# Residual and second-layer weights within the first layer's last group, four result buffers, and the next input loaded in the second layer and normalized by GpSimd

## The chip, the cores and the metric

The kernel runs on one core of one Trainium2 chip. A core has TensorE (matrix products into PSUM), VectorE, ScalarE and GpSimd (which has no access to PSUM) and SyncE, here a queue that issues DMAs. The engines run side by side, each through its own program in order, and meet at semaphores. The metric is the device time of one execution in microseconds; the median of the runs counts. In the profile PE is TensorE, PEld its weight loads, DVE VectorE, ACT ScalarE, POOL GpSimd and SP SyncE; L233 is line 233 of the kernel before.

## What is computed

Two layers over x of shape (2, 1024, 512), two batches that don't touch each other except in one mean of the first layer's gate:

```python
x = L0_attn_hidden_states
xn = _layernorm(x)
s = _L0_attn_ref(xn, ...)          # 32 heads of 128, 8 key-value heads, band |i-j| < 128 masked out
g = _silu(_L0_ffn_ref(xn, ...))    # router over 128 slots, top 8, gate
x = x + s * g
xn = _layernorm(x)
s = _L1_attn_ref(xn, ...)          # 32 heads of 16, 8 key-value heads, causal
g = _silu(_L1_ffn_ref(xn, ...))    # one effective 512x512 weight and a bias
x = x + s * g
```

## The kernel before

The two batches run one after the other (the loop over b in every engine's block). 1024 rows are 8 tiles of 128; every float32 product is made of three reduced-precision ones, from a high part and a remainder of each operand (`hilo`, lines 230 to 235), so nearly every operand is first copied to a high part (`_hi`, ScalarE) and then subtracted to a low part (`_lo`, VectorE or GpSimd).

**Start of a batch.** ScalarE issues the load of x into `xn` (line 1170) when the batch before has finished its contexts, VectorE normalizes it tile by tile (line 1423), TensorE transposes each tile (line 781), ScalarE and VectorE write `xT_hi` and `xT_lo` (lines 1127, 1403). PSUM holds two tiles of it, and `xT_lo` of tile t frees its bank for tile t + 2. SyncE begins with a wait for both result buffers' stores (line 441) and then loads the first weights; ScalarE turns weight 0 into its high part behind tile 1 (line 1176), GpSimd makes the low part. The first matmul after the transposes is `lump(0)` (line 813). Then come the projections of the first group and the first layer's gate, whose silu g0 goes to a scratch in memory (line 473). It is kept as twice the silu, so that a factor 0.5 is due later.

**First layer.** A loop over 256 steps and a tail, to step 262 (`LAST`), written out by hand for each engine. A step is one head of one tile of rows; 32 steps are a group of four heads. In step t TensorE makes the scores of t, the product with v of a pair some steps back, and the transposes of the probabilities of step t - 2. VectorE's order in a step is the reciprocal of t - 1, the maximum of t, an output add if there is one, `oT_lo`, then `pT_lo` of t - 2 (lines 1550 to 1568); ScalarE scales t - 1, makes `pT_hi` of t - 2 and the exponent of t. Every fourth step TensorE makes an output projection `oproj(u)`, which VectorE adds to `acc` (`add_out`, line 1547), u = 56 to 63 in the last group, in steps 234 to 262. GpSimd rotates q and k and makes low parts of weights ahead of use; in the last group it has nothing left after step 235.

**Hand-over to the second layer.** SyncE loads x into `q1` and g0 into `gx` when the last q is ready (lines 487, 489), and the second layer's weights `w1_f` after the last output add (line 490). After that add VectorE makes, for four tiles at a time, x + 0.5 s g in `acc`, statistics and variance plus epsilon (lines 1577 to 1589), GpSimd the power to -0.5 (line 632); ScalarE and then GpSimd and VectorE split the weights (lines 1291, 636, 1591). Then `xn1(t)` normalizes a tile into `gx` (line 1623), and TensorE transposes it and makes the second layer's projections of tile t - 1 (lines 951 to 970).

**Second layer and result.** Attention with its own rings of PSUM banks, then `y_part`; VectorE makes each result tile from PSUM, `gx` and `acc` in two operations (lines 1711, 1714), and SyncE stores it (line 501). There are two buffers `y_sb`, so tile t waits for the store of tile t - 2 (line 1710):

```python
if t >= 2:
    dve.wait_ge(s[f"y_stored{t % 2}"], ONE + 8 * NT * b + 16 * (t // 2))
```

Memory is laid out by phases that share addresses: `phx` and its parts for the first layer, `phd` for the second; `p1` and `sumT` of the second layer lie on `xT_hi` and `xT_lo`.

Of the kernel before, what the change touches and what calls it, by code (L numbers as in the profile page):

```python
# [7 lines left out]
F = mybir.dt.float32  # L8
# [6 lines left out]
P = 128  # L15
# [19 lines left out]
VS = 32  # L35
SUM_AT = 16
NP1 = 2
ONE = 1


def build(nc, a, out):

    ctx = ExitStack()
    with ctx:
# [25 lines left out]
        with xts:  # L70
            xT_hi = sbuf(xts, "xT_hi", [P, EC, S], R)
            xT_lo = sbuf(xts, "xT_lo", [P, EC, S], R)
        p1 = sbuf(ctx, "p1", [P, 3, GQ, 512])
        sumT = sbuf(ctx, "sumT", [P, 2, S])
        acc = sbuf(ctx, "acc", [P, NT, E])
        psum = ctx.enter_context(nc.psum_tensor("psum", [P, 8, 512], F))
# [82 lines left out]
        with phd:  # L159


            q1 = sbuf(phd, "q1", [P, NT, E])
            gx = sbuf(phd, "gx", [P, NT, E])
            k1 = sbuf(phd, "k1", [P, NT, KV1 * D1])
            bias_b = sbuf(phd, "bias_b", [P, E])
            q_st = sbuf(phd, "q_st", [P, 2, NT, GQ, HS], R)
            k_st = sbuf(phd, "k_st", [P, 2, NT, 2, HS], R)
            v_st = sbuf(phd, "v_st", [P, NT, KV1, VS])
            ctxT = sbuf(phd, "ctxT", [P, EC, S])
            phc = ExitStack()  # L170
            with phc:
                w1_f = sbuf(phc, "w1_f", [P, EC, W1N + E])
                w1_hi = sbuf(phc, "w1_hi", [P, EC, W1N + E], R)
                w1_lo = sbuf(phc, "w1_lo", [P, EC, W1N + E], R)
                st1 = sbuf(phc, "st1", [P, NT, 6])
                mv1 = sbuf(phc, "mv1", [P, NT, 2])
                rs1 = sbuf(phc, "rs1", [P, NT])
                ra = sbuf(phc, "ra", [P, QK1])
                rb = sbuf(phc, "rb", [P, QK1])
                g_lin = sbuf(phc, "g_lin", [P, 2, E])  # L180
                g_exp = sbuf(phc, "g_exp", [P, 2, E])
            kT1 = sbuf(phd, "kT1", [P, 3, S], R)
            wo1 = sbuf(phd, "wo1", [P, EC, E])
            y_sb = sbuf(phd, "y_sb", [P, 2, E])
# [6 lines left out]
            o_st = sbuf(phd, "o_st", [P, 2, 512])  # L191

# [15 lines left out]
            "gx_loaded", "x1_stats", "x1_rstd", "w1_loaded0", "w1_loaded1", "w1_hi_done", "w1_lo_done", "qkv_psum",  # L208
# [4 lines left out]
            "nm_max", "sums_in", "recip1", "recip_out", "recip_spread", "y_ready", "y_stored0", "y_stored1",  # L213
# [5 lines left out]
            "sync": ("y_stored0", "y_stored1", "o_moved0", "o_moved1",),  # L219
# [114 lines left out]
        LAST = GQ * (NU - 1) + 10  # L334

# [80 lines left out]
        def _(sp):  # L416
# [21 lines left out]
            for b in range(B):  # L438

                for k in range(2):  # L440
                    sp.wait_ge(s[f"y_stored{k}"], ONE + 8 * NT * b)
# [54 lines left out]
                sp.dma_start(bias_b[:], a["bias1"].partition_broadcast(P)[:, 0, :]).then_inc(s["w1_loaded1"], 16)  # L496

                def store(t):

                    sp.wait_ge(s["y_ready"], ONE + NT * b + t + 1)  # L500
                    sp.dma_start(a["out3"][b, :, :].rearrange("(t p) e -> t p e", p=P)[t, :, :],
                                 y_sb[:, t % 2, :]).then_inc(s[f"y_stored{t % 2}"], 16)
# [38 lines left out]
            for k in range(2):  # L541
                sp.wait_ge(s[f"y_stored{k}"], ONE + 8 * NT * B)
# [4 lines left out]
        def _(pool):  # L547
# [26 lines left out]
            for b in range(B):  # L574
# [32 lines left out]

                split_lo(0)
# [21 lines left out]
                for h in range(2):  # L630
                    pool.wait_ge(s["x1_stats"], 2 * b + h + 1)
# [1157 lines left out]
```

## Time and profile before

| | |
|---|---|
| median of 3 runs | 3542.34 us (3541.32 to 3545.69) |
| profiled execution, its own time | 3540.04 us |
| its span, first to last instruction | 3538.3 us, mean granted clock 0.968 |
| TensorE busy | 3333.5 us, 94% of the span |
| VectorE, ScalarE, GpSimd busy | 2297.2, 2363.0 and 1256.0 us |
| chain that ended last, by engine | TensorE 83%, VectorE 5%, ScalarE 5%, issue 3%, GpSimd 2%, DMA 1% |

The share of busy time is a mean over stages with different limits: the long loops of the first layer, with TensorE always at work, and short stages between them in which it waits. A stage is read from its own stretch of the trace: the windows view gives each engine's busy time in it, the timeline which operation ran when and what ended the idle time before it. The spans of GpSimd's instructions are rough.

### The profile page before, as it was taken

Reading aid. Unit: us, or ns where it says so; the run is one execution under the profiler, and the core shown is the slowest. Engines: PE = TensorE matmul, PEld = TensorE weight load, DVE = VectorE, ACT = ScalarE, POOL = GpSimd, SP = SyncE. Lnnn points to the kernel's source line nnn. Section 1 sums busy time; section 2 is a strip of 40 time slices with the busy share of each in tenths; the row PEclk is TensorE's granted clock in tenths of the full one; section 3 lists DMA queues with packets and bytes.
Section 4 is the critical chain, followed back from the end, with each engine's and each line's share of the span. In section 5 each row is a group of like instructions: output and inputs, shape, how many; then the busy total and the mean of one; then the engine's idle time right before and its main releaser. Section 6 shows DMA issues by size and latency. Waiting matters only on the chain.

```text
span 3538.3 us, 57311 instructions
## 1 busy us (share of the span) xinstructions
PE 3333.5 (94%) x21024; PEld 2760.0 (78%) x21024; DVE 2297.2 (65%) x4837; ACT 2363.0 (67%) x4354; POOL 1256.0 (35%) x1431
## 2 busy tenths in 40 slices
PE   5899999999999997999879999999999999979998
PEld 3799999999999996744358999999999999966443
DVE  4666656666665676788456666666666656767883
ACT  2577777777777784177626777777777777823774
POOL 2543343434334321333225343433334342132431
PEclk8999999999999998799979999999999999987999
DMA  4211110111111010000022110111111110100001
GB/s 161 72 31 39 28 43 19 46 28 39 35 32 40 22 63 33 13 16 16 23 92 77 26 43 25 46 31 31 38 29 41 30 40 22 57 33 14 16 16 45
DMA packets 75959, 137.01 MB, mean 39 GB/s; under 512 B 14274, under 2 KB 14788, under 8 KB 75172
## 3 DMA queue, kind: packets, MB, share of 16 engines
q1 hardware_dynamic: 73316, 128.11, 13.0%
q10 hardware_dynamic: 2368, 5.24, 0.4%
q8 instruction: 171, 2.80, 0.3%
q14 instruction: 104, 0.85, 0.1%
HBM read 76.29 MB, written 9.83 MB: 24 GB/s over the span
## 4 chain that ended last, share of the span: by engine, by line
PE 83%; DVE 5%; ACT 5%; issue 3%; POOL 2%; DMA 1%; POOLq 0%; DVEq 0%; SPq 0%; ACTq 0%
PE psum L233 20%; PE psum L235 20%; PE psum L234 20%; PE psum L884 11%; PE psum L1036 4%; PE psum L1014 3%; ACT p L1320 3%; PE psum L995 2%; PE psum L1005 1%; PE psum L1049 1%; DVE nm L1661 1%; DVE junk L1658 1%; DVE xn L1491 0%; DMA pr_x<-in_x 0%; POOL k_st L652 0%
## 5 line engine op out<-in xcount | busy, mean ns | idle before, releaser
L1526 DVE TENSOR_TENSOR pT_lo<-psum,pT_hi 128x512 fp32r<-128x512 f32 (+1 forms) x1024 | 591.6, 619 | 484.4 <-ACT pT_hi L1242 477.4
L1234 ACT ACTIVATE probs<-probs,stat 128x896 f32<-128x896 f32 x512 | 535.7, 1046 | 203.6 <-DVE stat L1518 202.5
L1228 ACT ACTIVATE probs<-psum,stat 128x896 f32<-128x896 f32 x512 | 518.5, 1013 | 101.1 <-DVE stat L1512 100.8
L1512 DVE TENSOR_REDUCE stat<-psum 128x1 f32<-128x896 f32 x512 | 558.9, 1092 | 17.6
L1242 ACT ACTIVATE pT_hi<-psum 128x512 fp32r<-128x512 f32 (+1 forms) x1024 | 500.1, 544 | 65.5 <-PE psum L884 60.3
L233 PE MATMUL psum<-pT_hi,v_lo 128*128 128x256 f32 x1792 | 499.4, 279 | 7.6 <-issue 7.6
L235 PE MATMUL psum<-pT_hi,v_hi 128*128 128x256 f32 x1792 | 499.4, 279 | 0.0
L234 PE MATMUL psum<-pT_lo,v_hi 128*128 128x256 f32 x1792 | 498.1, 278 | 0.0
L884 PE MATMUL psum<-ident,probs 128*128 128x128 f32 x3584 | 475.4, 273 | 0.2
L605 POOL TENSOR_TENSOR qT_lo<-q_f,qT_hi 128x512 fp32r<-128x512 f32 x128 | 166.3, 1299 | 855.2 <-ACT qT_hi L1159 855.2
L233 PE MATMUL psum<-kT_hi,qT_lo 128*128 128x512 f32 (+1 forms) x1024 | 416.6, 407 | 13.3 <-ACT probs L1228 4.8
L884 PEld LDWEIGHTS psum<-ident,probs 128*128 128x128 f32 x3584 | 408.7, 141 | 19.9 <-issue 0.6
L1320 ACT ACTIVATE p<-psum 128x512 f32<-128x512 f32 (+3 forms) x768 | 323.4, 502 | 145.4 <-PE psum L1014 143.1
L235 PE MATMUL psum<-kT_hi,qT_hi 128*128 128x512 f32 (+1 forms) x1024 | 377.1, 368 | 0.0
L234 PE MATMUL psum<-kT_lo,qT_hi 128*128 128x512 f32 (+1 forms) x1024 | 374.4, 366 | 0.0
L233 PEld LDWEIGHTS psum<-pT_hi,v_lo 128*128 128x128 f32 x1792 | 337.0, 188 | 13.9 <-issue 9.0
L234 PEld LDWEIGHTS psum<-pT_lo,v_hi 128*128 128x128 f32 x1792 | 336.9, 188 | 4.9
L235 PEld LDWEIGHTS psum<-pT_hi,v_hi 128*128 128x128 f32 x1792 | 338.7, 189 | 0.0
L1014 PEld LDWEIGHTS psum<-qTb,kT 64*128 64x128 f32 x768 | 122.9, 188 | 231.2 <-ACT p L1320 156.3
L1014 PE MATMUL psum<-qTb,kT 64*128 64x512 f32 (+3 forms) x768 | 245.7, 403 | 44.3 <-ACT p L1320 42.6
L1005 PE MATMUL psum<-kT,qTa 64*128 64x512 f32 (+3 forms) x768 | 253.4, 448 | 6.1 <-DVE nm L1661 3.7
L1658 DVE CUSTOM_DVE_ANT_0 junk<-psum,mask_q 128x512 bf16<-128x512 f32 (+3 forms) x512 | 224.7, 485 | 23.7 <-PE psum L1005 23.3
(228 smaller groups left out, 6909.2 us busy)
## 6 DMA issues: line engine op xcount, KB each, us to landing
swp<-raw SPq DMA_DIRECT2D x320, 128.0 KB, 2.4
w_st<-in_wq SPq DMA_DIRECT2D x64, 256.0 KB, 2.7
w_st<-in_wo SPq DMA_DIRECT2D x64, 256.0 KB, 2.7
pr_x<-in_x SPq DMA_DIRECT2D x1, 4096.0 KB, 14.0
xn<-in_x ACTq DMA_DIRECT2D x2, 2048.0 KB, 9.3
w_st<-in_wk SPq DMA_DIRECT2D x16, 256.0 KB, 2.6
w_st<-in_wv SPq DMA_DIRECT2D x16, 256.0 KB, 2.6
g_scratch<-xn SPq DMA_DIRECT2D x2, 2048.0 KB, 7.4
```

The source lines that it names most:

```text
L233: pe.matmul(dst, ll, rh, start=start, stop=False)
L234: pe.matmul(dst, lh, rl, start=False, stop=False)
L235: return pe.matmul(dst, lh, rh, start=False, stop=stop)
L884: last = pe.matmul(psum[:, TA + i // 4, (i % 4) * P:(i % 4 + 1) * P], probs[:, t % 3, i * P:(i + 1) * P], ident[:], start=True, stop=True, ...
L1005: pe.matmul(psum[:, QM + n % NQM, 0:w], qTa[rows, p, i * P:(i + 1) * P], kT1[rows, g % 3, k0:k0 + w], start=True, stop=True).then_inc(s["q ...
L1014: pe.matmul(psum[:, KM + n % NKM, 0:w], kT1[rows, g % 3, i * P:(i + 1) * P], qTb[rows, 2 * (g % 2) + j // 2, q0:q0 + w], start=True, stop= ...
L1228: act.activation(probs[:, t % 3, :], psum[:, 2 * (t % 2):2 * (t % 2) + 2, :] .rearrange("p a n -> p (a n)")[:, 0:KEYS], ACT.Exp, bias=stat ...
L1234: act.activation(probs[:, t % 3, :], probs[:, t % 3, :], ACT.Copy, scale=stat[:, 2, t % 4:t % 4 + 1])\
L1242: act.activation(pT_hi[:, (t // 2) % 2, 4 * k:4 * k + n, (t % 2) * P:(t % 2 + 1) * P], psum[:, TA + k, 0:n * P].rearrange("p (k n) -> p k ...
L1320: act.activation(p1[:, c % 3, j, 0:w], psum[:, KM + n % NKM, 0:w], ACT.Exp).then_inc(s["km_exp"], 1)
L1512: dve.tensor_reduce(stat[:, 0, t % 4:t % 4 + 1], psum[:, 2 * (t % 2):2 * (t % 2) + 2, :] .rearrange("p a n -> p (a n)")[:, 0:KEYS], AX.X, ...
L1526: dve.tensor_tensor(pT_lo[dst], psum[:, TA + k, 0:n * P].rearrange("p (k n) -> p k n", k=n), pT_hi[dst].bitcast(F), ALU.subtract).then_inc ...
```

## The change

- **Memory.** `x_s` and `g_s` (x and g0 of tiles 0 to 6) lie on `xT_hi` and `xT_lo`, which are free when the last q and k are made; `x_last` and `g_last` hold tile 7. `w1_f` and `w1_lo` share one place, and the second layer's other buffers move behind it, with four buffers `y_sb` instead of two.
- **SyncE.** The loads of x, g0 and the second layer's weights go out when the last q, k and weight of the first layer are ready; only the bias stays behind the last output add. At the start of a batch the wait for the stores moves behind the loads of weights 0 and 1.
- **GpSimd.** In the last group it makes the residual of tiles 0 to 6 (multiply, add), each after its output add, and all of the weights' split, in eight pieces (cast, subtraction); the powers are taken in four parts. At the start of a batch it normalizes the eight tiles of `xn`.
- **VectorE.** Statistics of tiles 0 to 6 in steps 244, 245, 246, 249, 252, 256 and 260, normalizing of tiles 0 to 5 in steps 257, 258, 259 and 261, tile 6 behind the loop, and only tile 7's residual after the last add. It no longer normalizes `xn` or splits `w1`.
- **ScalarE.** No split of `w1`; the evacuation of the second layer's `xT` waits for seven tiles' statistics. The load of the next batch's x goes out when the second layer's projections are done. The factor 0.5 is applied to v as it leaves PSUM.
- **TensorE.** At the start of a batch its transposes no longer wait for all results.

```diff
+            x_s = sbuf(xgs, "x_s", [P, NT - 1, E])
+            g_s = sbuf(xgs, "g_s", [P, NT - 1, E])
...
+        STATS_AT = {NS - 12: 0, NS - 11: 1, NS - 10: 2, NS - 7: 3, NS - 4: 4, NS: 5, NS + 4: 6}
+        XN_AT = {NS + 1: (0, 1), NS + 2: (2, 3), NS + 3: (4,), NS + 5: (5,)}
...
@@ sync @@
-                for k in range(2):
-                    sp.wait_ge(s[f"y_stored{k}"], ONE + 8 * NT * b)
...
+                sp.wait_ge(s["ctx_ready"], ONE + NQ1 * b)
                 load_item(0)
                 load_item(1)
+                for k in range(NY):
+                    sp.wait_ge(s[f"y_stored{k}"], ONE + 4 * NT * b)
...
                 sp.wait_ge(s["q_ready"], NQ * (b + 1))
-                sp.dma_start(q1[:], xb).then_inc(s["xx_loaded"], 16)
+                sp.wait_ge(s["k_ready"], 2 * KV0 * (b + 1))
+                sp.wait_ge(s["w_ready"], NI * (b + 1))
                 sp.wait_ge(s["g0_stored"], 16 * (b + 1))
-                sp.dma_start(gx[:], g0b).then_inc(s["gx_loaded"], 16)
-                sp.wait_ge(s["oproj_evac"], NU * (b + 1))
+                sp.dma_start(g_s[:], g0b[:, 0:NT - 1, :]).then_inc(s["gx_loaded"], 16)
+                sp.dma_start(x_s[:], xb[:, 0:NT - 1, :]).then_inc(s["xx_loaded"], 16)
                 for h in range(2):
                     cs = slice(2 * h, 2 * h + 2)
                     sp.dma_start(w1_f[:, cs, 0:W1N], a["w_qkv1"][:, cs, :]).then_inc(s[f"w1_loaded{h}"], 16)
...
-                sp.dma_start(bias_b[:], a["bias1"].partition_broadcast(P)[:, 0, :]).then_inc(s["w1_loaded1"], 16)
+                sp.dma_start(g_last[:], g0b[:, NT - 1, :]).then_inc(s["gx_loaded"], 16)
+                sp.dma_start(x_last[:], xb[:, NT - 1, :]).then_inc(s["xx_loaded"], 16)
+                sp.wait_ge(s["oproj_evac"], NU * (b + 1))
+                sp.dma_start(bias_b[:], a["bias1"].partition_broadcast(P)[:, 0, :]).then_inc(s["bias_loaded"], 16)
@@ gpsimd @@
+                for t in range(NT):
+                    n = NT * b + t
+                    pool.tensor_scalar(xn[:, t, :], xn[:, t, :], mv0[:, n, 0:1], rstd0[:, n:n + 1], ALU.subtract, ALU.mult)\
+                        .then_inc(s["xn_ready"], 1)
                 split_lo(0)
...
+                def residual(t):
+
+                    pool.wait_ge(s["oproj_evac"], NU * (b + 1) - NT + t + 1)
+                    pool.tensor_tensor(acc[:, t, :], acc[:, t, :], g_s[:, t, :], ALU.mult).then_inc(s["x1_mul"], 1)
+                    pool.wait_ge(s["x1_mul"], (NT - 1) * b + t + 1)
+                    pool.tensor_tensor(acc[:, t, :], acc[:, t, :], x_s[:, t, :], ALU.add).then_inc(s["x1_sum"], 1)
+
+                def w1_split(n):
...
+                    pool.tensor_copy(w1_hi[:, c, cols], w1_f[:, c, cols]).then_inc(s["w1_hi_done"], 1)
+                    pool.wait_ge(s["w1_hi_done"], 8 * b + n + 1)
+                    pool.tensor_tensor(w1_lo[:, c, cols], w1_f[:, c, cols], w1_hi[:, c, cols].bitcast(F), ALU.subtract)\
+                        .then_inc(s["w1_lo_done"], 1)
...
+                pool.wait_ge(s["gx_loaded"], 32 * (b + 1))
+                pool.wait_ge(s["xx_loaded"], 32 * (b + 1))
+                residual(0)
+                residual(1)
+                residual(2)
+                for n in range(3):
+                    w1_split(n)
+                residual(3)
+                w1_split(3)
+                w1_split(4)
+                rstd1(0, 4)
+                residual(4)
+                w1_split(5)
+                w1_split(6)
+                residual(5)
+                w1_split(7)
+                rstd1(4, 6)
+                residual(6)
+                rstd1(6, 7)
+                rstd1(7, 8)
@@ scalar @@
-                                       psum[:, M if f % 2 == 0 else O, :].rearrange("p (k n) -> p k n", k=2), ACT.Copy)\
+                                       psum[:, M if f % 2 == 0 else O, :].rearrange("p (k n) -> p k n", k=2), ACT.Copy, scale=0.5)\
...
+                act.wait_ge(s["x1_stats"], NT * (b + 1) - 1)
                 for t in range(NT + 1):
                     if t < NT:
                         hi_of(t, 2 * NT * b + NT)
...
                 act.wait_ge(s["ffn_done"], NT * (b + 1))
+                if b + 1 < B:
+                    load_x(b + 1)
@@ vector @@
+                def stats1(t):
+
+                    dve.bn_stats(st1[:, t, :], acc[:, t, :])
+                    dve.drain()
+                    dve.bn_aggr(mv1[:, t, :], st1[:, t, :])
+                    dve.drain()
+                    dve.tensor_scalar(rs1[:, t:t + 1], mv1[:, t, 1:2], LN_EPS, None, ALU.add).then_inc(s["x1_stats"], 1)
...
+                    if t in STATS_AT:
+                        dve.wait_ge(s["x1_sum"], (NT - 1) * b + STATS_AT[t] + 1)
+                        stats1(STATS_AT[t])
+                    for n in XN_AT.get(t, ()):
+                        xn1(n)
+
+
+                dve.drain()
+                xn1(NT - 2)
+                lo_of(0, 2 * NT * b + NT)
+                end = acc[:, NT - 1, :]
...
+                dve.tensor_tensor(end, end, g_last[:], ALU.mult)
+                dve.drain()
...
+                dve.tensor_tensor(end, end, x_last[:], ALU.add)
+                dve.drain()
+                stats1(NT - 1)
...
-                    if t >= 2:
-                        dve.wait_ge(s[f"y_stored{t % 2}"], ONE + 8 * NT * b + 16 * (t // 2))
-                    dve.scalar_tensor_tensor(y_sb[:, t % 2, :], psum[:, QM + t % YT, :], 0.5, gx[:, t, :],
+                    if t >= NY:
+                        dve.wait_ge(s[f"y_stored{t % NY}"], ONE + 4 * NT * b + 16 * (t // NY))
+                    dve.scalar_tensor_tensor(y_sb[:, t % NY, :], psum[:, QM + t % YT, :], 0.5, gx[:, t, :],
```

## Rows read from the trace of the kernel before

**Rows 1.** The page, section 2: TensorE's busy tenths in 40 slices of the span.

```profile
PE   5899999999999997999879999999999999979998
```

**Rows 2.** Windows: length, each engine's busy us (instructions), granted clock, DMA share, GB/s.

```profile
1376.85:1401.47 24.62, 1.94 (x8) 1.60 (x9) 22.50 (x28) 5.87 (x4) 13.52 (x3) 0.60 0.34 117
...
1401.47:1410.55 9.08, 9.08 (x37) 7.48 (x38) 3.39 (x8) 0.00 (x0) 0.00 (x0) 0.76 0.00 0
...
1410.55:1417.92 7.37, 7.37 (x42) 6.33 (x41) 4.60 (x11) 1.12 (x2) 4.02 (x19) 1.00 0.01 2
...
1784.90:1808.55 23.65, 8.53 (x34) 5.87 (x33) 13.26 (x24) 7.28 (x12) 6.41 (x4) 0.57 0.61 215
...
3147.83:3157.50 9.67, 9.67 (x37) 7.97 (x38) 3.42 (x8) 0.00 (x0) 0.00 (x0) 0.71 0.01 2
```

**Rows 3.** Timeline, VectorE, first hand-over: start, us, line, operation, [idle before].

```profile
1373.34 0.42 DVE L1532 TENSOR_TENSOR oT_lo<-psum,oT_hi 128x256 fp32r<-128x256 f32 x1 [3.19 <-ACT oT_hi L1250]
...
1376.88 0.69 DVE L1547 TENSOR_TENSOR acc<-psum,acc 128x512 f32<-128x512 f32 x1 [3.11 <-PE psum L235]
...
1382.40 2.47 DVE L1584 BATCH_NORM_STATS2 st<-acc 128x6 f32<-128x512 f32 x4
...
1385.40 0.17 DVE L1589 TENSOR_SCALAR rs<-mv 128x4 f32<-128x4 f32 x1
...
1393.20 2.39 DVE L1589 TENSOR_SCALAR rs<-mv 128x4 f32<-128x4 f32 x1
...
1400.63 0.69 DVE L1403 TENSOR_TENSOR xT_lo<-psum,xT_hi 128x512 fp32r<-128x512 f32 x1 [1.40 <-ACT xT_hi L1127]
...
1401.24 0.54 DVE L1623 TENSOR_SCALAR gx<-acc,mv,rs 128x512 f32<-128x512 f32 x1
```

**Rows 4.** Timeline, GpSimd, first hand-over.

```profile
1388.62 6.95 POOL L636 TENSOR_TENSOR w_lo<-w_f,w_hi 128x2560 fp32r<-128x2560 f32 x1
...
1395.67 3.60 POOL L632 TENSOR_TENSOR rs<-rs,minus_half 128x4 f32<-128x4 f32 x1
```

**Rows 5.** Windows, in the tail of the first batch's loop.

```profile
1359.00:1366.00 7.00, 5.36 (x30) 5.02 (x30) 2.14 (x6) 3.39 (x8) 0.00 (x0) 0.76 0.00 0
```

**Rows 6.** Timeline, VectorE, end of step 244 and start of step 245.

```profile
1314.86 1.16 DVE L1526 TENSOR_TENSOR pT_lo<-psum,pT_hi 128x512 fp32r<-128x512 f32 x2
...
1316.23 0.16 DVE L1518 RECIPROCAL stat<-stat 128x1 f32<-128x1 f32 x1 [0.21 <-ACT probs L1228]
```

**Rows 7.** Groups by form, GpSimd: busy us, mean ns, idle before.

```profile
L605 POOL TENSOR_TENSOR qT_lo<-q_f,qT_hi 128x512 fp32r<-128x512 f32 x128 | 166.3, 1299 | 855.2 <-ACT qT_hi L1159 855.2
...
L665 POOL CAST q_st<-q 128x512 fp32r<-128x512 f32 x24 | 14.0, 614 | 0.0
```

**Rows 8.** DMA issues between 1280 and 1300: KB each, us to landing.

```profile
gx<-g_scratch SPq DMA_DIRECT2D x1, 2048.0 KB, 13.7
```

**Rows 9.** Timelines, change of batch: GpSimd, VectorE, SyncE, ScalarE.

```profile
1765.83 0.67 POOL L680 TENSOR_SCALAR_AFFINE_SELECT p<-p 128x512 f32<-128x512 f32 x1 [2.25 <-ACT p L1320]
...
1790.72 0.69 DVE L1711 SCALAR_TENSOR_TENSOR y_sb<-psum,gx 128x512 f32<-128x512 f32 x1 [5.52 <-DMA out<-y_sb]
...
1795.93 0.34 SPq L450 DMA_DIRECT2D w_st<-in_wk  x1
...
1798.66 0.63 ACT L1147 ACTIVATE wkv_hi<-w_st 128x512 fp32r<-128x512 f32 x1 [1.31 <-DMA w_st<-in_wk]
```

**Rows 10.** Timelines, start of the first batch: ScalarE, TensorE.

```profile
48.51 0.63 ACT L1147 ACTIVATE wkv_hi<-w_st 128x512 fp32r<-128x512 f32 x1 [3.70 <-DMA w_st<-in_wk]
...
60.29 0.79 PE L233 MATMUL psum<-xT_hi,wkv_lo 128*128 128x512 f32 x1 [1.41 <-DVE xT_lo L1403]
```

**Rows 11.** Timeline, VectorE, end of the second batch.

```profile
3532.95 0.69 DVE L1711 SCALAR_TENSOR_TENSOR y_sb<-psum,gx 128x512 f32<-128x512 f32 x1 [0.77 <-DMA out<-y_sb]
```

**Rows 12.** Timeline, VectorE at 1861; tile y_sb (duration min/median/max, first and last start).

```profile
1861.16 1.12 DVE L1491 SCALAR_TENSOR_TENSOR xn<-ex_a,xn 128x512 f32<-128x512 f32 x1
...
L1714 DVE TENSOR_TENSOR y_sb<-y_sb,acc x16: 692/693/693, 1765.3 to 3535.1; 128x512 f32<-128x512 f32 x16
```

More of the change, by code:

```diff
@@ L38 @@
 ONE = 1
+NY = 4
 def build(nc, a, out):
@@ L72, in build @@
             xT_lo = sbuf(xts, "xT_lo", [P, EC, S], R)
+        xgs = ExitStack()
+        with xgs:
+            x_s = sbuf(xgs, "x_s", [P, NT - 1, E])
+            g_s = sbuf(xgs, "g_s", [P, NT - 1, E])
         p1 = sbuf(ctx, "p1", [P, 3, GQ, 512])
@@ L75, in build @@
         acc = sbuf(ctx, "acc", [P, NT, E])
+        st1 = sbuf(ctx, "st1", [P, NT, 6])
+        mv1 = sbuf(ctx, "mv1", [P, NT, 2])
+        rs1 = sbuf(ctx, "rs1", [P, NT])
         psum = ctx.enter_context(nc.psum_tensor("psum", [P, 8, 512], F))
@@ L159, in build @@
         with phd:
[L162 to L169, printed above, removed]
             phc = ExitStack()
             with phc:
-                w1_f = sbuf(phc, "w1_f", [P, EC, W1N + E])
                 w1_hi = sbuf(phc, "w1_hi", [P, EC, W1N + E], R)
+                phf = ExitStack()
+                with phf:
+                    w1_f = sbuf(phf, "w1_f", [P, EC, W1N + E])
                 w1_lo = sbuf(phc, "w1_lo", [P, EC, W1N + E], R)
[L175 to L181, printed above, removed]
+                x_last = sbuf(phc, "x_last", [P, E])
+                g_last = sbuf(phc, "g_last", [P, E])
             kT1 = sbuf(phd, "kT1", [P, 3, S], R)
             wo1 = sbuf(phd, "wo1", [P, EC, E])
-            y_sb = sbuf(phd, "y_sb", [P, 2, E])
             qTa = sbuf(phd, "qTa", [P, NP1, S], R)
@@ L191, in build @@
             o_st = sbuf(phd, "o_st", [P, 2, 512])
+            y_sb = sbuf(phd, "y_sb", [P, NY, E])
+            gx = sbuf(phd, "gx", [P, NT, E])
+            q1 = sbuf(phd, "q1", [P, NT, E])
+            k1 = sbuf(phd, "k1", [P, NT, KV1 * D1])
+            bias_b = sbuf(phd, "bias_b", [P, E])
+            q_st = sbuf(phd, "q_st", [P, 2, NT, GQ, HS], R)
+            k_st = sbuf(phd, "k_st", [P, 2, NT, 2, HS], R)
+            v_st = sbuf(phd, "v_st", [P, NT, KV1, VS])
+            ctxT = sbuf(phd, "ctxT", [P, EC, S])
+            ra = sbuf(phd, "ra", [P, QK1])
+            rb = sbuf(phd, "rb", [P, QK1])
+            g_lin = sbuf(phd, "g_lin", [P, 2, E])
+            g_exp = sbuf(phd, "g_exp", [P, 2, E])
         s = {n: sem(n) for n in (
@@ L540, in _ @@
                     store(t)
-            for k in range(2):
-                sp.wait_ge(s[f"y_stored{k}"], ONE + 8 * NT * B)
+            for k in range(NY):
+                sp.wait_ge(s[f"y_stored{k}"], ONE + 4 * NT * B)
             sp.wait_ge(s["g0_stored"], 16 * B)
@@ L773, in _ @@
             for b in range(B):
-                pe.wait_ge(s["y_ready"], ONE + NT * b)
+                need(pe, "km_exp", NKR * b)
                 def transposed(t, src, base):
@@ L1286, in _ @@
                         w_hi(n)
-                for h in range(2):
-                    act.wait_ge(s[f"w1_loaded{h}"], (32 + 16 * h) * (b + 1))
-                    act.activation(w1_hi[:, 2 * h:2 * h + 2, :], w1_f[:, 2 * h:2 * h + 2, :], ACT.Copy)\
-                        .then_inc(s["w1_hi_done"], 1)
+                act.wait_ge(s["x1_stats"], NT * (b + 1) - 1)
                 for t in range(NT + 1):
```

94 lines of the change are left out of this document (37 added, 57 removed).

## The prediction

> **What bounds the kernel now.** The page's slices come first [rows 1]: through the body of each first layer TensorE is busy without a gap, and only a few slices fall below nine tenths: the start, the two places where the first layer of a batch hands over to the second, and the change of batch. The windows view of these places [rows 2] shows what there is to gain. Between the last output projection and the first matmul of the second layer's projections 24.62 us pass in which TensorE works 1.94 us (eight transposes) and VectorE 22.50; the second batch repeats this within 0.01 us. The first tile behind it takes 9.08 us at a granted clock of 0.76 (9.67 at 0.71 in the second batch), where the next takes 7.37 at 1.00. At the change of batch 23.65 us pass with TensorE at 8.53. The change is worth what it takes out of these places, less what it lays on the engines beside TensorE in the last group.
>
> **Hand-over, twice.** Today the last add ends at E = 1376.88 + 0.69 = 1377.57 [rows 3], and the first projection matmul starts where the first window ends, at 1401.47 [rows 2]: E + 23.9. Between lie, in series, two rounds of residual and statistics for four tiles each, a wait of VectorE for GpSimd, a split of the weights and the first transposes. The change puts the residual of tiles 0 to 6 on GpSimd, their statistics on VectorE inside the loop, and the weights' load and split into the last group. What is late next? Tile 6: its statistics stand in step 260 behind the last pair's oT_lo, which ends at 1373.34 + 0.42 [rows 3], so they end near 1374.9. GpSimd's power takes 3.60 us on a 128x4 tile [rows 4]; I take 3.3 for one column: 1378.2 = E + 0.6. Then normalizing tile 6, 0.54, and xT_lo of tile 0, 0.69 [rows 3], give E + 1.9; with semaphores I take E + 2.3. ScalarE's evacuation of tile 0, which now waits for the statistics of tile 6, and TensorE's first transposes fit beside the power. Tile 7's residual, statistics and power (0.69 twice, 1.1 and 3.3) end some 8 us after E, and TensorE needs tile 7 only seven tiles of 7.37 later; the bias, now loaded alone behind E, is first read after one tile. Gain 23.9 - 2.3 = **21.6 us a batch**; bounds 20 (a power of 3.6 and a blocked scalar operation) and 22.4 (no wait for the power).
>
> **The clock behind it.** The first tile loses 9.08 - 7.37 = 1.7 us and 9.67 - 7.37 = 2.3 us today [rows 2]. After the change TensorE stops for under 1 us, transposes, and stops some 1.4 us more. In the loop's tail 1.64 us without TensorE in 7.00 came with a granted clock of 0.76, so part of it at 1.2 instead of 2.4 GHz [rows 5]: it can go either way, from 0 to 4.0 us for both batches. I take half, **2.0**.
>
> **What the last group must carry.** SyncE: eight DMAs (two of 1.75 MB, four of weights with 2.5 MB together, two of 0.25 MB) go out at about 1284, when the last q is ready; today two of 2 MB go there, the second landing 13.7 us after its issue [rows 8]. SyncE's queue is otherwise empty until the last add, so nothing is passed. At that rate 6.5 MB are in by about 1306. GpSimd, idle in this stretch, waits for all of it and then pays 2 x 1.30 = 2.6 us for a residual tile, and for an eighth of the weights a cast and a subtraction of 640 columns, 1.25 x (0.614 + 1.30) = 2.4 [rows 7]. Tile 0 is done by 1309; VectorE asks for it at the end of step 244, about 1316 [rows 6]. The eight pieces, behind waits for output projections, end about 1358, before the tail; a wait there holds up only pieces and later residuals.
>
> VectorE pays 2.47 / 4 for a tile's statistics, 0.17 for the scalar operation behind them [rows 3], and an aggregate and drains: about 1.1 us, seven times; normalizing costs 0.54 a tile. It does not set the time, but it sits in the loop: the reciprocal of step 245 waits only 0.21 us for ScalarE's exponent [rows 6]. Behind the statistics queue that reciprocal, then ScalarE's scaling and exponent, then TensorE's scores. TensorE holds other work for part of a step, and each fourth step has an output projection of 12 matmuls (2.7 us, by the columns of the 7.37) in which the loop catches up. Steps 244 to 246 stand together and cost 3.3 us, with a projection only in 246. Also, a scalar operation of VectorE that starts while GpSimd runs waits until GpSimd is done: 2.39 us instead of 0.17, ending with GpSimd's subtraction of 6.95 [rows 3, 4]. The statistics end with such an operation, and GpSimd is splitting weights from 1314 to 1321, so up to 1.6 us more for two of them. Bounds 0 and 3 us a batch; I take a loss of **1.0**, nearer to zero as the projection follows at once. The normalizing lies in the tail, where VectorE idles. The factor 0.5 moves into v's evacuation, with the same instructions and operands: nothing.
>
> **Change of batch.** Today result 6 waits 5.52 us, from 1785.20, for a store that shares the DMA engines with the 2 MB input; the first weight load goes out at 1795.93, when all stores have landed, ScalarE takes it at 1798.66 [rows 9], and the first matmul starts at 1808.55, the end of the window [rows 2]. With four buffers results 6 and 7 follow at 1.4 us each: 1788.0. The input is loaded in the second layer (one issue on ScalarE's queue, some 0.4 us, hidden by its wait for the q stacks) and normalized by GpSimd behind its last mask at 1766.5 [rows 9], eight operations between 0.614 (its cast) and 1.30 us (two inputs) [rows 7]; I take 0.65, as they have one input. It is done between 1772 and 1777. The weight: issued behind store 7, at 1788.8, usable 2.7 us later [rows 9] at 1791.5; ScalarE copies it in 0.63, and being in order evacuates tile 2 only then. Three pairs of tiles need evacuation 0.6, xT_lo 0.69 and the next pair's transposes 1.0, less the first transposes, plus what shows of three copies, and semaphores: 7.4 us. First matmul near 1799.5, **9.0** earlier; bounds 7 and 10.5. SyncE's wait for the stores now holds up the cosine tables and the weights from the third on, needed later than that.
>
> **Start.** Weight 0 comes no earlier (its load waits for another DMA), and ScalarE copies it at 48.51; the first matmul starts at 60.29 [rows 10]. With the tiles normalized by GpSimd, the chain of the last paragraph gives 48.51 + 0.63 + 7.5 = 56.7: **3.6**, bounds 2 (GpSimd at 1.30 an operation, so late with the first split) and 4.5. **End.** Result 6's wait of 0.77 us goes [rows 11]: **0.8**.
>
> Sum: 2 x 21.6 + 2.0 - 2 x 1.0 + 9.0 + 3.6 + 0.8 = 56.6 us. The profiled execution took 3540.04, its span 3538.3; less 56.6 it is 3483.4. The median shown is 2.3 above that execution, so the forecast is **3485.7**.
>
> **Rivals.** (a) The statistics throttle the loop: steps 244 to 252 lose 5 us in each batch instead of 1.0. For it speaks the 0.21 us [rows 6]; against it, the projection steps. 3485.7 + 2 x 4 = 3493.7. (b) GpSimd's normalizing collides with results 0 to 3 at the end of batch 0. The row: an operation of VectorE with two SBUF inputs took 1.12 us while GpSimd worked; the adds of the results, of the same size, take 0.69 today, with GpSimd nearly idle [rows 12]. If three adds wait 1.3 each, result 3 comes 4 us late, TensorE's projections of tiles 4 to 7, which reuse the banks, start late, and with some 0.6 us of slack 3.4 of the 9.0 go: 3489.1. The Trainium skill's "SBUF — State Buffer", section "SBUF: two separate sides", calls this an exclusive lock on a port pair, held for a whole instruction, against two-input VectorE operations too. By that rule the adds wait for whole GpSimd operations; the row agrees with a delay, not with its full size. (c) The change does not do what it says: TensorE finds its weights or tile 0 late at the hand-over, 5 us twice: 3495.7. (d) Slower: GpSimd waits for the last of the eight loads before its first residual, and VectorE for GpSimd in step 244, with the whole loop behind it. This costs nothing up to a landing at 1313 and then one for one; 56.6 us are gone when the loads land 28 us later, at 1341, in both batches. At 35 us late: 3542.3 + 2 x 7 = 3556. The 13.7 us for 4 MB [rows 8] speak against it.
>
> **How the numbers follow.** Forecast 0.70, (a) 0.16, (b) 0.05, (c) 0.06, (d) 0.03. The bounds of the terms, not all at one end, give 3477 to 3493 for the forecast; with (a) and (c) the range is 3477 to 3499. About 0.2% (7 us) is what a measurement of this kernel can tell from no change. Faster 0.96: all but (d) and a little; same 0.01; slower 0.03.
>
> **What would show it.** Right: the first projection matmul within 3 us of the last add; a last group within 2 us of its old length; the first matmul of batch 1 some 15 us behind the last of batch 0; the first of batch 0 near 56.7. Wrong: stops of TensorE at steps 245 to 249 with VectorE's statistics in the chain (a); result adds above 0.69 us (b); GpSimd's power or weights in the chain behind the last add for over 1 us (c); GpSimd's residual in it at 1316 (d).

## The result and the profile after

The changed kernel took 3500.6 us (median of 3497.69 to 3505.07), the kernel before in the same runs 3543.1: a ratio of 0.9881, 95% interval 0.9864 to 0.9898. That is 42.5 us faster; 56.6 were forecast, and the median lies 1.6 us above the upper end of the range. Profiled, the two executions took 3540.04 and 3497.69 us, 42.3 apart.

The table puts the start (or end) of the same instruction in three traces side by side; each trace is one execution. The last column is the changed kernel with 224 unused bytes, an experiment below. "Gain" is what the stretch from the mark above took less than in the kernel before.

| mark, us from the start of the span | before | after | gain | forecast | after + 224 B | gain |
|---|---|---|---|---|---|---|
| first scores reduced, batch 0 | 123.64 | 124.04 | -0.4 | 3.6 | 122.72 | 0.9 |
| step 240 | 1297.83 | 1303.69 | -5.5 | 0 | 1297.02 | -0.1 |
| end of the last add (E) | 1377.57 | 1383.47 | 0.0 | -1.0 | 1376.71 | 0.0 |
| first score matmul, second layer | 1467.67 | 1451.93 | 21.6 | 22.6 | 1443.22 | 23.6 |
| end of the last output matmul | 1784.92 | 1770.64 | -1.5 | 0 | 1762.54 | -2.1 |
| first scores reduced, batch 1 | 1871.53 | 1847.32 | 9.9 | 9.0 | 1838.81 | 10.4 |
| step 240 | 3045.77 | 3026.99 | -5.4 | 0 | 3013.10 | -0.1 |
| end of the last add (E) | 3123.93 | 3106.34 | -1.2 | -1.0 | 3092.44 | -1.2 |
| first score matmul, second layer | 3214.86 | 3173.56 | 23.7 | 22.6 | 3159.25 | 24.1 |
| end of the last output matmul | 3531.89 | 3490.03 | 0.6 | 0 | 3475.94 | 0.3 |
| end of the span | 3538.28 | 3495.96 | 0.5 | 0.8 | 3481.86 | 0.5 |

(The clock's 2.0 stands with the two hand-overs. The first matmul comes at 60.46 and 60.45 in the last two kernels; their first scores differ by more, so the first line is uncertain by about a microsecond.) Two lines hold the error: the loops lost 10.9 us in all that were in no term, and the start gained nothing. The page of the changed kernel shows neither; it shows what was meant to go, the low slices of [rows 1] at the two hand-overs (a 7 in each). What is left under nine tenths is the start, the change of batch and the end:

```profile
PE   5899999999999999999889999999999999999998
```

**The hand-over.** The windows of the changed kernel (length; busy us of PE, PEld, DVE, ACT, POOL; granted clock; DMA share; GB/s), to be read beside [rows 2]:

```profile
1382.75:1385.74 2.99, 1.09 (x8) 0.88 (x9) 2.07 (x4) 1.08 (x2) 0.00 (x0) 1.00 0.22 73
1385.74:1394.72 8.98, 8.98 (x41) 7.43 (x41) 5.63 (x13) 0.00 (x0) 0.67 (x2) 0.81 0.01 5
1394.72:1402.15 7.43, 7.43 (x43) 6.30 (x42) 4.58 (x10) 1.12 (x2) 4.03 (x20) 1.00 0.01 3
1770.64:1784.85 14.21, 6.44 (x34) 4.77 (x31) 8.20 (x14) 6.95 (x12) 6.10 (x4) 0.66 0.62 203
3105.62:3108.62 3.00, 1.10 (x9) 0.89 (x9) 2.08 (x4) 1.08 (x2) 0.00 (x0) 1.00 0.30 66
3108.62:3116.04 7.42, 7.42 (x41) 6.29 (x41) 5.63 (x13) 0.00 (x0) 0.67 (x2) 1.00 0.04 11
```

From the end of the last output projection to the first projection matmul 2.99 and 3.00 us pass instead of 24.62. Timeline of the first of them:

```profile
1380.84 0.79 POOL L673 TENSOR_TENSOR rs<-rs,minus_half 128x1 f32<-128x1 f32 x1 [3.25 <-DVE rs L1607]
...
1382.78 0.69 DVE L1598 TENSOR_TENSOR acc<-psum,acc 128x512 f32<-128x512 f32 x1 [1.56 <-PE psum L244]
...
1383.52 1.09 PE L836 MATMUL psum<-ident,gx 128*128 128x128 f32 x8 [0.78 <-DVE acc L1598]
1383.56 0.55 DVE L1613 TENSOR_SCALAR gx<-acc,mv,rs 128x512 f32<-128x512 f32 x1
1384.28 1.08 ACT L1186 ACTIVATE xT_hi<-psum 128x512 fp32r<-128x512 f32 x2 [5.06 <-PE psum L836]
1384.90 0.69 DVE L1462 TENSOR_TENSOR xT_lo<-psum,xT_hi 128x512 fp32r<-128x512 f32 x1 [0.80 <-ACT xT_hi L1186]
```

GpSimd's power ends before E; what is left behind E is the chain of transposes, evacuation (the copy out of PSUM) and xT_lo.

**The loop.** Windows from step 72 to step 132 of batch 0, kernel before and then changed kernel:

```profile
481.17:766.51 285.34, 285.34 (x1821) 259.90 (x1820) 187.19 (x350) 220.01 (x386) 114.91 (x91) 1.00 0.14 35
```

```profile
482.98:769.98 287.00, 287.00 (x1821) 260.46 (x1820) 187.25 (x349) 220.29 (x386) 115.06 (x91) 1.00 0.13 35
```

The same 1821 matmuls, TensorE busy for the whole of both, the clock at 1.00 in both, and 1.66 us more. So no wait has been added: the matmuls themselves take longer.

**The start.** Timeline of the changed kernel, to be read beside [rows 10]:

```profile
38.16 16.51 POOL L629 TENSOR_SCALAR xn<-xn,mv,rstd 128x512 f32<-128x512 f32 x8 [9.03 <-DMA xn<-in_x]
...
54.64 1.28 POOL L599 TENSOR_TENSOR wkv_lo<-w_st,wkv_hi 128x512 fp32r<-128x512 f32 x1
...
55.95 5.07 SPq L460 DMA_DIRECT2D w_st<-in_wq  x3
...
58.57 0.63 ACT L1206 ACTIVATE wq_hi<-w_st 128x512 fp32r<-128x512 f32 x1 [3.89 <-DMA w_st<-in_wq]
59.10 0.58 ACT L1186 ACTIVATE xT_hi<-psum 128x512 fp32r<-128x512 f32 x1
...
60.46 0.79 PE L242 MATMUL psum<-xT_hi,wkv_lo 128*128 128x512 f32 x1 [4.61 <-DVE xT_lo L1462]
```

GpSimd normalizes at 2.06 us a tile, so the first weight split starts at 54.64, the next weight is loaded behind it, ScalarE waits for that weight in order, and the last tile's evacuation stands behind ScalarE's copy. The first matmul comes at 60.46, as before.

### The profile page after: what moved, and what is told of

It reads as the page before. It is cut to its first block, busy times and chain, and to the rows that moved or that the text cites. A ratio compares the mean times of both kernels' runs of the same rounds, so it can differ in the third digit from the quotient of the medians.

```text
span 3496.0 us, 57407 instructions
## 1 busy us (share of the span) xinstructions
PE 3340.6 (96%) x21024; PEld 2756.1 (79%) x21024; DVE 2264.2 (65%) x4823; ACT 2353.8 (67%) x4350; POOL 1339.0 (38%) x1509
## 4 chain that ended last, share of the span: by engine, by line
PE 84%; ACT 5%; DVE 4%; issue 3%; POOL 2%; DMA 1%; POOLq 0%; DVEq 0%; SPq 0%; ACTq 0%
PE psum L242 20%; PE psum L244 20%; PE psum L243 20%; PE psum L940 11%; PE psum L1092 4%; PE psum L1070 3%; ACT p L1379 3%; PE psum L1051 2%; PE psum L1061 1%; PE psum L1105 1%; DVE nm L1715 1%; DVE junk L1712 1%; POOL xn L629 0%; DVE xn L1542 0%; DMA pr_x<-in_x 0%
## 5 line engine op out<-in xcount | busy, mean ns | idle before, releaser
L612 POOL TENSOR_TENSOR q_f<-raw,cosT 128x512 f32<-128x512 f32 x128 | 166.8, 1303 | 200.9 <-ACT raw L1212 191.5
```

## The experiments

Two theories carried the first four runs. **S**: the change also moved st1, mv1 and rs1, which the diff ahead of the prediction does not show; they now lie ahead of the weights, keys, queries, probabilities and values of the first layer (xT stays where it was), 192 + 64 + 32 = 288 bytes a partition, and where tiles begin sets how long matmuls take. **G**: GpSimd's price ate the start.

**224 and 32 unused bytes.**

```diff
         rs1 = sbuf(ctx, "rs1", [P, NT])
+        pad = sbuf(ctx, "pad", [P, 56])
```

> The changed kernel with 224 unused bytes per partition behind rs1, so a shift of 512 bytes: every tile of the first layer begins at the same place modulo 512 bytes as in the kernel before. Theory S: the drift goes whatever the period is up to 512 bytes, about 3490, and each group of four steps takes what it took before (20.77 instead of 20.93 us, 18.54 instead of 18.70). Theory V: nothing changes, 3500 within 2 us.

Measured 3485.2 us, ratio 0.9836 [0.9823, 0.9850]. The same 60 steps:

```profile
480.31:765.64 285.33, 285.33 (x1821) 259.89 (x1820) 187.22 (x350) 220.16 (x386) 114.91 (x91) 1.00 0.13 35
```

The 1.66 us are gone, and with them the drift of both loops (table). With 8 instead of 56 floats:

> The changed kernel with 32 unused bytes per partition behind rs1, nothing else. The statistics tiles st1, mv1 and rs1 now lie ahead of everything that the first layer uses and shift it by 288 bytes: its tiles begin at 32 modulo 64 bytes where they began at 0 before. In the trace of the changed kernel TensorE's loop falls behind by 5.5 us in each batch, in small steps at the projections and the value products. Theory S (start addresses): with 320 bytes of shift the tiles begin at 0 modulo 64 again, the drift of 10.9 us goes, 3500.6 - 10.9 = about 3490. Theory V (the factor 0.5 in v's evacuation, or the longer program): nothing changes, 3500 within 2 us. If the period that counts is longer than 64 bytes, something between or beyond.

Measured 3493.2 [0.9844, 0.9871], 285.96 us for the 60 steps: part of it is gone. A shift by a multiple of 64 bytes (320) is not enough.

**The layout without the change.**

```diff
         acc = sbuf(ctx, "acc", [P, NT, E])
+        pad = sbuf(ctx, "pad", [P, 72])
```

> The kernel before with 288 unused bytes per partition behind acc, nothing else: the first layer's tiles begin where they begin in the changed kernel, and nothing of the change is in it. Theory S: slower by the drift and by nothing else, 3543 + 10.9 = 3554, with 20.93 us for the groups of four steps that took 20.77. Theory V: 3543 within 2 us.

Measured 3553.1, ratio 1.0028 [1.0017, 1.0038]: slower by 10.2 us with nothing of the change in it.

```profile
482.28:769.29 287.01, 287.01 (x1821) 260.47 (x1820) 187.31 (x350) 220.08 (x386) 114.96 (x91) 1.00 0.13 34
```

That is the changed kernel's 287.00: the shift by itself makes the drift, and S stands so far. v's factor 0.5, which this version lacks and the one with 224 bytes has, costs nothing, as forecast.

**GpSimd normalizes half of batch 0.**

```diff
-                for t in range(NT):
+                for t in range(0, NT, 2 if b == 0 else 1):
...
+                if b == 0:
+                    dve.wait_ge(s["x_loaded"], 16)
+                    xn_odd(1)
+                    xn_odd(3)
```

> The changed kernel, in which in batch 0 GpSimd normalizes only the even four tiles and VectorE the odd four. In the changed kernel GpSimd's eight operations take 16.51 us, 2.06 each, and the first weight split, behind them on its queue, begins at 54.64 instead of 49.22, so that the second weight is loaded late and ScalarE, in order, holds the last tile for it. Theory G (that price is why the start gained nothing): GpSimd is done near 46.4, before the first weight, and the first matmul starts near 57 as the prediction had it, 3.5 us earlier than 60.46: about 3497. Rival: the first matmul still waits for the chain of transposes and evacuations, or for the DMA of the weight, and stays at 60 within 0.5 us: 3500.

Measured 3496.7 [0.9857, 0.9884], 3.9 less than the changed kernel; the intervals overlap, so it is the trace that decides.

```profile
38.44 8.71 POOL L629 TENSOR_SCALAR xn<-xn,mv,rstd 128x512 f32<-128x512 f32 x4 [9.15 <-DMA xn<-in_x]
...
56.19 0.80 PE L242 MATMUL psum<-xT_hi,wkv_lo 128*128 128x512 f32 x1 [1.56 <-DVE xT_lo L1465]
```

The first matmul, forecast at 56.7, comes at 56.19 once GpSimd has half as much to do. In the four versions with this edit it came between 56.19 and 57.98, in the changed kernel and the four that only pad it between 59.99 and 60.50. G stands.

**Both repairs**, the two diffs together.

> Both repairs at once: 224 unused bytes behind rs1 (first run of this kind: 3485.2) and the odd tiles of batch 0 normalized by VectorE (first matmul at 56.19 instead of 60.46). If the two are independent, as both theories hold, the gains add: 3485.2 - 4.0 = 3481. Rival: the earlier start is taken back by the granted clock of the prologue's stretch, 3485.

Measured 3483.9 [0.9819, 0.9849], the lowest of all versions; but only 1.3 us under the version with 224 bytes alone, which these runs cannot tell from it: that the two gains add is not shown. The first matmul came at 57.98 here, and the first scores were reduced at 121.58, 1.1 us earlier than with the 224 bytes alone.

**What GpSimd's 2.06 us are made of.** Two versions leave parts of the operation out.

```diff
-mv0[:, n, 0:1], rstd0[:, n:n + 1], ALU.subtract, ALU.mult)
+mv0[:, n, 0:1], None, ALU.subtract)
```

> The changed kernel with GpSimd's normalizing cut to one operation: it subtracts the mean and leaves the multiplication by the reciprocal deviation out, so what follows is computed from other numbers. It tells what the 2.06 us of the full operation are made of. If the two scalars by pointer or the two arithmetic steps cost, about half, 1.0 us; if it is the operation's kind with any scalar by pointer, 2.06 again; if the rule of thumb of the prediction (one input, no more than 1.30) holds for one step, 0.6 to 1.3. The start follows: at 1.0 an operation GpSimd is done by 46.5 and the first matmul comes near 57.

```diff
-mv0[:, n, 0:1], rstd0[:, n:n + 1], ALU.subtract, ALU.mult)
+0.0, 1.0, ALU.subtract, ALU.mult)
```

> The changed kernel with both steps of GpSimd's normalizing kept, but with the constants 0 and 1 instead of the two scalars by pointer, so that the input is left unnormalized. If the pointers cost, 0.6 to 1.3 us an operation and a first matmul near 57; if the two arithmetic steps cost, 2.06 again and the first matmul at 60.4.

The tile view of xn on GpSimd (duration ns min/median/max, first and last start) of the changed kernel, of the first of the two and of the second:

```profile
L629 POOL TENSOR_SCALAR xn<-xn,mv,rstd x16: 2070/2080/2162, 38.2 to 1766.7; 128x512 f32<-128x512 f32 x16
```

```profile
L629 POOL TENSOR_SCALAR xn<-xn,mv x16: 1560/1567/2092, 38.2 to 1762.4; 128x512 f32<-128x512 f32 x16
```

```profile
L629 POOL TENSOR_SCALAR xn<-xn x16: 1916/1917/2188, 38.5 to 1762.0; 128x512 f32<-128x512 f32 x16
```

Neither expectation holds as it stands: one step with one pointer takes 1.57 us, the second step with its own pointer adds 0.51, and two constants in place of the two pointers save 0.16. So this kind of operation is above GpSimd's two-input subtraction of 1.30 [rows 7] even with one step. The start follows the price: the first matmul came at 60.46 with 2.08 us an operation, at 59.46 with 1.92 and at 57.49 with 1.57 (one run each of the last two).

**Which places count.** Four runs moved tiles in other ways. All of the kernel before, by 288 bytes:

```diff
+        pad = sbuf(ctx, "pad", [P, 72])
         ident = sbuf(ctx, "ident", [P, P])
```

> The kernel before with 288 unused bytes ahead of its first tile, so that every tile moves by the same amount, xT and the accumulator too. With 288 bytes behind acc, where xT stands still, it took 3553.1. Theory S2 (distance between the two tiles of a matmul): all distances are as in the kernel before, 3543 within 2 us. Theory S1 (each tile's own start): now xT is off as well, 3553 or more.

Measured 3541.8, ratio 0.9998 [0.9988, 1.0007]: moving every tile by these 288 bytes costs nothing, moving some of them against the others does. Then the changed kernel with 104 and with 24 floats of padding:

> The changed kernel with 416 unused bytes behind rs1: a shift of 704, so that the first layer's tiles begin at 0 modulo 512 bytes (in the kernel before at 320, in the changed kernel at 96). Theory S1 (a tile should begin at a high power of two by itself): at least as good as the kernel before's addresses, 3485 or less, and the projections' matmuls below the 389 ns that most of them take in the kernel before. Theory S2 (what counts is the distance between the two tiles that a matmul reads, here the weights and xT, which stands still at 320): some of the drift comes back, 3488 to 3501.

> The changed kernel with 96 unused bytes behind rs1: a shift of 384, so that tiles begin where they do in the kernel before modulo 128 bytes, but not modulo 256 or 512 (192 instead of 320). If the period that counts is 128 bytes, no drift: groups of four steps of 20.77 and 18.54 us as in the kernel before, about 3485. If it is longer, some drift: between 3486 and 3500.

3489.7 [0.9833, 0.9866] and 3498.4 (one run, a shift by 3 x 128 bytes): 128 bytes are no period. The first of them has the projections at other durations. Groups by form (busy us, mean ns), steps 72 to 132, of the changed kernel, with 224 bytes, and with 416. The records of successive matmuls overlap, so a mean is longer than the time from one start to the next. The kernel before has the same 392, 392 and 391 as the version with 224 bytes, and 278 for its value products:

```profile
L243 PE MATMUL psum<-xT_lo,wq_hi 128*128 128x512 f32 x60 | 23.8, 396 | 0.0
L244 PE MATMUL psum<-xT_hi,wq_hi 128*128 128x512 f32 x60 | 23.8, 396 | 0.0
L242 PE MATMUL psum<-xT_hi,wq_lo 128*128 128x512 f32 x60 | 23.7, 396 | 0.0
```

```profile
L244 PE MATMUL psum<-xT_lo,wq_hi 128*128 128x512 f32 x60 | 23.5, 392 | 0.0
L243 PE MATMUL psum<-xT_hi,wq_lo 128*128 128x512 f32 x60 | 23.5, 392 | 0.0
L245 PE MATMUL psum<-xT_hi,wq_hi 128*128 128x512 f32 x60 | 23.4, 391 | 0.0
```

```profile
L245 PE MATMUL psum<-xT_hi,wq_hi 128*128 128x512 f32 x60 | 23.7, 394 | 0.0
L244 PE MATMUL psum<-xT_lo,wq_hi 128*128 128x512 f32 x60 | 23.5, 392 | 0.0
L243 PE MATMUL psum<-xT_hi,wq_lo 128*128 128x512 f32 x60 | 23.3, 388 | 0.0
```

From the last I made a theory of pairs. In the version with both repairs I moved the high halves of the weights alone (diff), then as a control the low halves alone:

```diff
+            pad_a = sbuf(phx, "pad_a", [P, 48])
             wq_hi = ...
+            wkv_hi = ...
+            pad_b = sbuf(phx, "pad_b", [P, 80])
             wq_lo = ...
-            wkv_hi = ...
             wkv_lo = ...
```

> The version with both repairs, and the projection weights laid out anew: first both high halves, 192 bytes further on modulo 512 than in the kernel before, then both low halves at their old place modulo 512. Theory S2 in its narrow form: a matmul takes longer by the distance between the tile that it moves (xT) and the weights that are loaded meanwhile, which are those of the next matmul. With all tiles 192 bytes further on the three projection matmuls took 388, 392 and 394 ns, at the old distance 392, 392 and 391; the first of them moves xT while a high half is loaded, the last while a low half is. So high halves moved and low halves not: 388, 392 and 391, 4 ns less for each of 640 triples, 2.6 us: 3483.9 - 2.6 = about 3481. Rival (the weights that a matmul itself works with count): the first keeps 392 and the last has 394, 1.4 us more.

> The control to the run before: the low halves 192 bytes further on, the high halves at their old place modulo 512. Narrow form of S2: the last of three matmuls, during which a low half is loaded, has 394 ns, the first keeps 392: some 2 us slower than the version with both repairs, 3486. Rival (own weights): the first has 388 and the last 391, faster by 2.6.

Measured 3492.8 [0.9844, 0.9877] and 3486.2 (one run). In the order wq_lo, xT_lo, wq_hi the three matmuls took 394, 394 and 396 ns, and 395, 391 and 393 in the control: the pair theory and its rival both fall. Two more runs on the kernel before asked which tiles matter. xT, and with it p1, sumT and acc, which lie between the two pads:

```diff
+        pad_a = sbuf(ctx, "pad_a", [P, 72])
         xts = ExitStack()
...
         acc = sbuf(ctx, "acc", [P, NT, E])
+        pad_b = sbuf(ctx, "pad_b", [P, 56])
```

> The kernel before with 288 unused bytes ahead of xT and 224 behind acc, so that xT lies 288 bytes further on and every first-layer tile 512, which is its old place by the earlier run with 224 bytes. If the pair that counts is xT and the weights: the three projection matmuls leave their 392, 392 and 391 ns for 393 to 397, and the value products, which read no xT, keep 278. If the weights count against other tiles, or by themselves, all keep their durations and the loop takes what it took in the kernel before.

```profile
L235 PE MATMUL psum<-pT_hi,v_lo 128*128 128x256 f32 x210 | 58.4, 278 | 0.0
...
L235 PE MATMUL psum<-xT_hi,wq_lo 128*128 128x512 f32 x60 | 23.8, 396 | 0.0
L237 PE MATMUL psum<-xT_hi,wq_hi 128*128 128x512 f32 x60 | 23.6, 394 | 0.0
L236 PE MATMUL psum<-xT_lo,wq_hi 128*128 128x512 f32 x60 | 23.6, 393 | 0.0
```

The projections change and the value products do not (3550.0, one run). But two of the output projections, which read no xT, change too: wo_lo with oT_hi takes 393 ns instead of 392, wo_hi with oT_lo 392 instead of 390. VectorE adds into acc in this loop, so the run does not show xT alone. And the probabilities, values and output weights, with xT, weights, keys and queries left where they were:

```diff
+                pad = sbuf(phb, "pad", [P, 72])
                 probs = sbuf(phb, "probs", [P, 3, KEYS])
```

> The kernel before with 288 unused bytes ahead of probs: probabilities, their transposes, values and output weights move together, the projection weights, keys and queries stay. If only the two operands of a matmul count, which keep their distance in every product of these tiles, nothing changes: value products 278 ns, projections 392, 392 and 391. If the value products take 279 as in the changed kernel, they depend on a tile that is not their operand, for one the weights that are loaded while they run.

```profile
L234 PE MATMUL psum<-pT_hi,v_lo 128*128 128x256 f32 x210 | 58.6, 279 | 0.0
...
L235 PE MATMUL psum<-xT_lo,wq_hi 128*128 128x512 f32 x60 | 23.8, 397 | 0.0
L234 PE MATMUL psum<-xT_hi,wq_lo 128*128 128x512 f32 x60 | 23.7, 396 | 0.0
L236 PE MATMUL psum<-xT_hi,wq_hi 128*128 128x512 f32 x60 | 23.4, 390 | 0.0
```

3557.3 (one run), the slowest of all, and two of three projections are 4 to 5 ns longer although neither of their operands has moved. So the place of tiles that a matmul does not read counts too. Two reasons offer themselves: the weights loaded meanwhile, or the tiles that other engines read and write. The trace speaks against both. From the start of the product of xT_lo and wq_hi to the next start, the kernel before needs 236, 231, 227 and 227 ns in the four places that this product has in a projection, this run 240, 236, 236 and 231, in all fifteen projections of the 60 steps within a nanosecond. The weights loaded in that time are wq_hi, which has not moved. And twice, here from 560.33 to 560.97 and from 713.14 to 713.78, VectorE, ScalarE and GpSimd are at 0.00 us and the DMA share at 0.00 around it: 230 and 231 ns, against 227 at the same places in the kernel before. So neither accounts for it there, and how the layout acts stays open.

## Why the prediction was right and wrong

**The hand-over: right, 21.63 against 21.6**, in both batches: the first matmul starts 2.27 us behind E, 2.3 was forecast. Its make-up was wrong: I had GpSimd's power at 3.3 us, from the 3.60 of [rows 4]; it took 0.79, and off the path. I put the transposes and ScalarE's evacuation beside the power; they are the path. That the 2.3 came out is luck; it was a small part of the 23.9. The 3.60 looks like a wait that was read as a price. Beside that power VectorE made a subtraction with both inputs in SBUF, in the kernel before:

```profile
1395.51 2.81 DVE L1591 TENSOR_TENSOR w_lo<-w_f,w_hi 128x2560 fp32r<-128x2560 f32 x1
```

The power ended 0.95 us behind it, the other power of that hand-over (3.00 us) 0.88 us behind another such operation, and the same in batch 1. In the changed kernel no power ran beside one, and a 128x4 power took 1.04 us. No run tests this.

**The clock: right in sum, by luck.** First tile 8.98 us at 0.81 in batch 0 and 7.42 at 1.00 in batch 1; both hand-overs together gave 45.3, with 45.2 forecast. From the first projection matmul to the first score matmul batch 0 took 66.19 us where it took 66.20, batch 1 64.94 where it took 67.03: all of the 2.0 came in one batch. The half was a choice between nothing and all, and with 224 bytes both batches met no low clock there (64.23 and 64.53). The reading behind it was also off: 9.08 and 9.67 are windows of 37 matmuls, 7.37 is one of 42; for 40 and 41 matmuls it is 9.43 and 9.99, so nearer 4.7 than 4.0 us were at stake. The second layer, with no term, lost 1.5 us in batch 0 and gained 0.6 in batch 1; in batch 0 a second stretch at a granted clock of 0.50, that is 1.2 GHz, came from 1536.2 to 1539.4, where the kernel before had one such stretch, behind the projections. The kernel before with 288 unused bytes had a second one too (0.50 from 1713.0 to 1719.8), so it does not take the change to bring it.

**The last group: right, 1.2 us in batch 1 against 1.0**; in batch 0 the loop's tail no longer met the low clock of [rows 5], which hid it. (The kernel before with 288 unused bytes did not meet it either, at 1.00 from 1364 to 1371.) From the maximum of step 244 to that of step 248 17.23 and 16.91 us pass where 15.53 passed in both batches; the next four steps give 0.15 and 0.19 back. The statistics hold up the reciprocal as described:

```profile
1325.72 0.68 DVE L1603 BATCH_NORM_STATS2 st<-acc 128x6 f32<-128x512 f32 x1
1326.47 0.18 DVE L1605 BATCH_NORM_AGGREGATE mv<-st 128x2 f32<-128x6 f32 x1
1327.05 0.15 DVE L1607 TENSOR_SCALAR rs<-mv 128x1 f32<-128x1 f32 x1 [0.39 <-issue]
1327.12 0.15 DVE L1569 RECIPROCAL stat<-stat 128x1 f32<-128x1 f32 x1
```

But the wait for GpSimd, up to 1.6 us in the forecast, did not come. The 0.39 us of idle time here fell while GpSimd had nothing to do, and the scalar operation of tile 0 ran in 0.16 us beside GpSimd's subtraction:

```profile
1322.51 1.56 POOL L667 TENSOR_TENSOR w_lo<-w_f,w_hi 128x640 fp32r<-128x640 f32 x1
```

```profile
1322.82 0.16 DVE L1607 TENSOR_SCALAR rs<-mv 128x1 f32<-128x1 f32 x1
```

So the 2.39 us of [rows 3], though both batches of the kernel before have them, are no rule for such operations; what made that wait is not shown. Rival (a) wanted 5 us in steps 244 to 252, 1.5 and 1.2 came. The loads went out at 1289.5 and had landed at 1311.5, 22 us later, as forecast (1284 to 1306; the loop was late). That is 10 us before VectorE asked for tile 0 at 1321.8, and GpSimd needed 2.6 of them: (d) did not come near.

**The change of batch: right, 9.4 us to the first matmul (9.0).** Here GpSimd's price was as wrong as at the start, and cost nothing:

```profile
1752.23 16.61 POOL L629 TENSOR_SCALAR xn<-xn,mv,rstd 128x512 f32<-128x512 f32 x8
...
1756.86 0.89 DVE L1768 TENSOR_TENSOR y_sb<-y_sb,acc 128x512 f32<-128x512 f32 x1
...
1774.13 0.37 SPq L460 DMA_DIRECT2D w_st<-in_wk  x1
```

It begins behind the last mask and ends at 1768.84, before the transposes (1770.48) and the weights. Of rival (b) there was little: three adds of results ran beside it, at 1753.83, 1755.45 and 1756.86, and took 0.69, 0.69 and 0.89 us. The Trainium skill ("SBUF — State Buffer", section "SBUF: two separate sides") would have such an add wait until GpSimd's running operation ends, up to 2.08 us here; these three show 0.2 us once.

**The end: 0.5 of 0.8.**

**The start: wrong by 4.0.** The failed step is the price of GpSimd's normalizing: "eight operations between 0.614 (its cast) and 1.30 us (two inputs) [rows 7]; I take 0.65, as they have one input". It took 2.06. The number of inputs was the wrong ruler, and both bounds were rows of other kinds of operation; neither was a bound. The lower end of my 2 to 4.5 us assumed 1.30. (The chain of 7.5 us that I took over is 7.4 a paragraph above: 0.1 us.)

**The loops: wrong by 10.9, with no term in the sum.** The parts that I costed in the loop were right. The failed step is a term that I put at nothing without a reason, the allocation: I read the moved lines as names, though three tiles now lie ahead of nearly all that 1821 matmuls read in 60 steps of the first layer. With TensorE busy without a gap there [rows 1], 1 to 5 ns on a matmul count in full. Put back by 224 bytes, the kernel takes 3485.2; the forecast was 3485.7. That nearness is partly luck: by the table's last column the start still lacks 2.7 us and the second layers 1.8, and the hand-overs have 2.5 more, the change of batch 1.4 and the last groups 0.8.

## What to carry to other kernels

Read a change of allocation as part of the change: work out by how many bytes each tile moves, and where the bound engine has no gap, measure a padded version before blaming an operation. A stretch with equal instruction counts, equal clock, no idle time and a longer window has longer instructions, and the groups by form name them. An operation that the trace does not show on an engine is not bounded by rows of other kinds on it; ask what stands behind it if it costs three times as much: at the change of batch nothing waited for it, at the start the first weight did. And look at what else runs beside an operation before taking its time for its price.

## What the runs showed of the hardware that was not expected

In these runs the durations of matmuls depend on where tiles lie in SBUF relative to one another: 388 to 397 ns for the same 128x512 projection, and the same for equal layouts (285.34 and 285.33 us for 1821 matmuls, 287.00 and 287.01). In the whole that was worth 10.7 us in the loops between the changed kernel and the one with 224 bytes more, and some 15 us between the kernel before and the worst layout tried (one run). The Trainium skill ("TensorE: Matmul & The Clock Gate", section "Step-by-step: what each phase is for") has weights loaded through a read port of their own, at no cost to the matmul that runs. That section says nothing of layout. The rows show 287.00 against 285.34 us by layout, 0.6%, and do not show that weight loads are the reason. GpSimd's operation with one tensor and two scalars takes 2.08 us on 128x512, against 1.30 for two tensors; its power on 128x4 took 1.04 us in the changed kernel where the row before showed 3.60, beside VectorE:

```profile
1343.41 1.04 POOL L673 TENSOR_TENSOR rs<-rs,minus_half 128x4 f32<-128x4 f32 x1 [6.74 <-DVE rs L1607]
```
